# Projection and statistics by half chunks, and the shared feed-forward six slots earlier

## The edit

The projection of a chunk goes by halves. Pairs 0 and 1 (batch 0, whose scans are the slots 0 to 15) are projected in the chunk's own walk at slots 19 and 22, pairs 2 and 3 in the next walk at slots 1 and 4. The statistics go by halves too, at slots 0 and 6 in place of one at slot 12. The feed-forward starts at slot 9. So walk 1 takes 5 tiles in place of 3, walks 2 and 3 take 8 as before, and 11 are left for the end, which has 12 steps before the routed experts join in place of 14. The conv of chunk 2 in walk 0 moves from slots 19 and 22 to 17 and 20. The routing and the stores move two steps, or four slots, earlier.

```diff
-FIRST = 15
+FIRST = 9
-PROJ = {1 + 3 * k: k for k in range(U // 2)}
-STATS = 12
+PROJ_OWN, PROJ_NEXT = {19: 0, 22: 1}, {1: 2, 4: 3}
+STATS = (0, 6)
-CONV_NEXT = {0: (19, 22), 1: (17, 20)}
+CONV_NEXT = {0: (17, 20), 1: (17, 20)}
-BURST = {4 + k: 2 * k for k in range(U // 2)}
-JOIN = 14
+BURST = {2 + k: 2 * k for k in range(U // 2)}
+JOIN = 12
...
+        def projected(c, j):
+
+            if j in PROJ_OWN:
+                return c, PROJ_OWN[j]
+            if j in PROJ_NEXT and c >= 1:
+                return c - 1, PROJ_NEXT[j]
+            return None
...
-                if c >= 2 and j in (21, 22):
-                    rows_r(c - 2, j - 21)
-                if c >= 2 and j in (22, 23):
-                    rows_h(c - 2, j - 22)
+                if c >= 2 and j in (17, 18):
+                    rows_r(c - 2, j - 17)
+                if c >= 2 and j in (19, 20):
+                    rows_h(c - 2, j - 19)
...
+            def roots_rows(f, h):
+                gp.wait_ge(S["rv3"], f * 2 + h + 1)
+                own = rs[:, 0, h * TPC:(h + 1) * TPC]
+                nc.gpsimd.tensor_tensor(own, own, expo[:, 0:TPC], ALU.pow).then_inc(S["sq3"], 1)
...
-                if there(f, 0) and j == STATS + 1:
-                    act.wait_ge(S["nm3"], f + 1)
-                    rows_in(f, 0)
-                    rows_in(f, 1)
-                if (u := tile_at(f, j, IN_T - 4)) is not None and not 0 <= u < 2:
+                if (u := tile_at(f, j, IN_T - 4)) is not None:
+                    act.wait_ge(S["nm3"], (q + u) // TPC + 1)
                     rows_in(f, u)
...
+            def proj_slot(c, j):
+                if (fk := projected(c, j - 1)) is not None:
+                    proj_add(*fk, 5)
+                if c >= 1 and j in STATS:
+                    aggregate(c - 1, STATS.index(j))
+                if c >= 1 and j - 2 in STATS:
+                    mean_term(c - 1, STATS.index(j - 2))
...
             def routing(s):
-                if s == 8:
+                if s == 6:
                     one_hot()
-                elif s == 9:
+                elif s == 7:
                     running_counts()
                     expert_ends()
...
-                if k == 0:
-                    pe.wait_ge(S["ye"], f * 2 + 2)
+                if k % 2 == 0:
+                    pe.wait_ge(S["ye"], f * 2 + k // 2 + 1)
...
-                if s < U // 2:
+                if s < 2:
                     if s == 0:
                         pe.wait_ge(S["r3"], FIRST_END - 2)
                         pe.wait_ge(S["lgc"], FIRST_END - 1)
                     else:
-                        pe.wait_ge(S["x1"], f * U + 2 * s)
-                    proj_pair(NC, f, s)
+                        pe.wait_ge(S["x1"], f * U + 2 * s + 4)
+                    proj_pair(NC, f, 2 + s)
```

More of the change, by code:

```diff
@@ L623, in slot @@
                     split_second(n)
-                if there(c - 1, 0) and j == STATS:
-                    gp.wait_ge(S["rv3"], c)
-                    nc.gpsimd.tensor_tensor(rs[:, 0, :], rs[:, 0, :], expo[:, 0:U], ALU.pow).then_inc(S["sq3"], 1)
+                if c >= 1 and j - 1 in STATS:
+                    roots_rows(c - 1, STATS.index(j - 1))
                 if (u := tile_at(c - 1, j, IN_T - 2)) is not None:
@@ L638, in _ @@
             for s in range(-1, ENDS - 1):
-                if s == 3:
-                    gp.wait_ge(S["rv3"], NC)
-                    nc.gpsimd.tensor_tensor(rs[:, 0, :], rs[:, 0, :], expo[:, 0:U], ALU.pow).then_inc(S["sq3"], 1)
+                if s in (0, 1):
+                    roots_rows(NC - 1, s)
                 if (q := FIRST_END + s + 1) < NT and q - FIRST_END >= 1:
@@ L926, in slot @@
                     nc.scalar.activation(parts_of(k)[0], raw[:, k % 2, :], ACT.Copy).then_inc(S["whi"], 1)
-                if c >= 2 and 19 <= j < 19 + U // 2:
-                    scaled(c - 2, 2 * (j - 19))
-                    scaled(c - 2, 2 * (j - 19) + 1)
+                if c >= 2 and 15 <= j < 15 + U // 2:
+                    scaled(c - 2, 2 * (j - 15))
+                    scaled(c - 2, 2 * (j - 15) + 1)
             unit_z(0)
@@ L990, in end_step @@
                     nc.scalar.activation(flat(aT[:, q % 2, 0, :, :]), PS[:, 6, :], ACT.Copy).then_inc(S["atv"], 1)
-                if s < 3:
-                    rows_in(NC - 2, U - 3 + s)
-                if s == 3:
[L994 to L999, removed]
+                if s == 0:
+                    rows_in(NC - 2, U - 1)
+                if s in (1, 2):
+                    act.wait_ge(S["nm3"], (NC - 1) * 2 + s)
+                    for u in range((s - 1) * TPC, s * TPC):
+                        rows_in(NC - 1, u)
+                if s == 3:
+                    score_tanh(NC - 2)
                 if s == 5:
-                    score_tanh(NC - 2)
-                if s == 7:
                     score_tanh(NC - 1)
-                if s in (6, 7, 8, 9):
+                if s in (4, 5, 6, 7):
                     for u in range(TPC):
-                        scaled(NC - 2 + (s - 6) // 2, (s - 6) % 2 * TPC + u)
+                        scaled(NC - 2 + (s - 4) // 2, (s - 4) % 2 * TPC + u)
             def step5(s):
@@ L1196, in _, with aggregate, mean_term @@
             step_u(0, 0)
-            def aggregate(which, rvs):
-                for u in range(U):
-                    ch.inc(V.bn_aggr(mv[:, which, u, :], st[:, u, :]))
+            def aggregate(f, h):
+                if f >= 1:
+                    v.wait_ge(S["n3"], f * U - (TPC if h == 0 else 0))
                 ch.wait()
[L1203 to L1209, removed]
+                for u in range(h * TPC, (h + 1) * TPC):
+                    ch.inc(V.bn_aggr(mv[:, 0, u, :], st[:, u, :]))
+                ch.wait()
+                V.tensor_scalar(rs[:, 0, h * TPC:(h + 1) * TPC], mv[:, 0, h * TPC:(h + 1) * TPC, 1], EPS, None, ALU.add) \
+                    .then_inc(S["rv3"], 1)
+            def mean_term(f, h):
+                v.wait_ge(S["sq3"], f * 2 + h + 1)
+                own = slice(h * TPC, (h + 1) * TPC)
+                V.scalar_tensor_tensor(nm[:, 0, own], mv[:, 0, own, 0], -1.0, rs[:, 0, own], ALU.mult, ALU.mult) \
+                    .then_inc(S["nm3"], 1)
             def y_out(c, X):
@@ L1229, in scan_tile, with proj_add @@
                                      ALU.mult, ALU.add).then_inc(S["sc"], 1)
[L1231 to L1247, removed]
+            def proj_add(f, k, bank):
+                v.wait_ge(S["o"], f * U + 2 * k + 2)
+                pair = flat(R[:, tok(f, 2 * k):tok(f, 2 * k) + 2, :])
+                V.tensor_tensor(pair, pair, PS[:, bank, :], ALU.add).then_inc(S["x1"], 2)
+                v.wait_ge(S["x1"], f * U + 2 * k + 2)
+                for u in (2 * k, 2 * k + 1):
+                    ch.inc(V.bn_stats(st[:, u, :], Rt(f, u)))
+            def proj_slot(c, j):
[5 more added lines that the diff above has]
+                    mean_term(c - 1, STATS.index(j - 2))
             def score_max(f):
@@ L1307, in slot @@
                         unit_nm(i)
-                if there(c - 1, 0):
-                    proj_slot(c, c - 1, j)
+                proj_slot(c, j)
                 ffn_slot(c - 1, j)
@@ L1340, in one_hot @@
                 v.wait_ge(S["lg8"], U)
+                v.wait_ge(S["wst0"], 16 * (PIECES // 2))
                 ch.link(V.tensor_reduce(mx, LG[:, :, :], axis=AX.X, op=ALU.max))
@@ L1409, in routing @@
             def routing(s):
-                if s == 8:
+                if s == 6:
                     one_hot()
-                elif s == 9:
+                elif s == 7:
                     running_counts()
                     expert_ends()
-                elif s == 10:
+                elif s == 8:
                     places()
                     one_hot_rows(0)
-                elif s == 11:
+                elif s == 9:
                     one_hot_rows(1)
-                elif s == 12:
+                elif s == 10:
                     one_hot_tiles(0)
                     one_hot_tiles(1)
-                elif s == 13:
+                elif s == 11:
                     row_ids()
@@ L1439, in end_step @@
                     y_out(f, 1)
+                    aggregate(f, 0)
+                if s in (1, 2):
+                    mean_term(f, s - 1)
+                if s == 4:
+                    score_end(NC - 2)
                 if s == 6:
-                    score_end(NC - 2)
-                if s == 8:
                     score_end(NC - 1)
@@ L1447, in end_step @@
                                     ALU.subtract).then_inc(S["htl"], 1)
-                if s < U // 2:
[L1449 to L1459, removed]
+                if s < 2:
+                    proj_add(f, 2 + s, 7)
+                if s == 1:
+                    aggregate(f, 1)
                 if (q := FIRST_END + s - 1) < NT:
@@ L1607, in bank_free @@
                     pe.wait_ge(S["a"], (c - 1) * U + u + 1)
```

(34 more changed lines are left out.)

## The program it belongs to

```
h = _layernorm(x) * (1 + ca) + sa
x = x + ga * attn(h)      # layer norm, in_proj to 96, conv of 3, silu, selective scan with 16 states, out_proj, + h
h = _layernorm(x) * (1 + cb) + sb
logits = h @ router_w                                  # 8 experts, the best one is used
shared = silu(h @ shared_gate_w) * (h @ shared_up_w) @ shared_down_w
xr = h * sigmoid(top_logit)
routed = (up(xr) * silu(gate(xr))) @ down_proj[expert] # gate_up_proj[expert]
x = x + gb * (shared + routed)
```

## The kernel as it stood

| | |
|---|---|
| median of 3 runs | 711.65 us (711.33 to 716.96) |
| the profiled execution | 713.52 us, its span 711.7 us |
| busy in the span | PE 594.8, DVE 545.0, POOL 441.7, ACT 337.1 us |
| share of the chain that ended last | PE 52%, DVE 22%, issue 11%, ACT 7%, POOL 5%, DMA 2% |
| mean granted clock of TensorE | 0.951 of full speed |

### Profiler output for the unedited kernel

The page is one execution under the profiler, slowest core; times in us unless marked ns, Lnnn a source line. Parts: engine busy times, 40 slices in busy tenths (PEclk is TensorE's granted clock), DMA queues, the critical chain, the costliest instruction groups (busy, mean ns, idle before and its releaser), DMA issues.

```text
span 711.7 us, 11111 instructions
## 1 busy us (share of the span) xinstructions
PE 594.8 (84%) x3232; PEld 350.2 (49%) x3232; DVE 545.0 (77%) x1075; ACT 337.1 (47%) x706; POOL 441.7 (62%) x444
## 2 busy tenths in 40 slices
PE   4766767877867889988888799799679999999993
PEld 1442444343332345544455456575456666666662
DVE  4878998898878698889998987568846666666663
ACT  0358456688446665568554463453133333333330
POOL 1166786567998689987776782520077766666622
PEclk9899789999987999999999999999899999999998
DMA  7802222324656456454955559913043232222310
GB/s 220 227 1 83 77 80 60 105 77 127 210 167 185 138 159 186 141 172 153 308 176 166 181 171 381 419 54 129 30 118 101 88 88 86 72 85 89 85 32 9
DMA packets 58188, 96.75 MB, mean 136 GB/s; under 512 B 12008, under 2 KB 29683, under 8 KB 57012
## 3 DMA queue, kind: packets, MB, share of 16 engines
q1 hardware_dynamic: 49300, 80.27, 35.3%
q0 software_dynamic: 5616, 14.43, 7.1%
q10 hardware_dynamic: 3216, 1.35, 0.8%
HBM read 70.58 MB, written 26.35 MB: 136 GB/s over the span
## 4 chain that ended last, share of the span: by engine, by line
PE 52%; DVE 22%; issue 11%; ACT 7%; POOL 5%; DMA 2%; SPq 0%; DVEq 0%; POOLq 0%; ACTq 0%
PE PS L1680 9%; PE PS L1681 9%; PE PS L1682 9%; PE PS L1623 5%; DVE WR L1228 5%; DVE PS L1221 4%; PE PS L1687 3%; POOL WR L595 2%; PE PS L1666 2%; PE PS L1524 2%; PE PS L1558 2%; PE PS L1576 2%; PE PS L1566 1%; PE PS L1614 1%; DVE av L1272 1%
## 5 line engine op out<-in xcount | busy, mean ns | idle before, releaser
L595 POOL TENSOR_TENSOR WR<-WR 128x512 f32<-128x512 f32 x96 | 126.6, 1321 | 44.6 <-DVE WR L1228 41.7
L1228 DVE TENSOR_TENSOR_SCAN WR<-WR,PS 128x512 f32<-128x512 f32 x96 | 122.9, 1280 | 12.4 <-issue 5.9
L1623 PE MATMUL PS<-WR,CST 128*128 128x512 f32 x192 | 107.8, 644 | 5.1 <-POOL WR L595 3.0
L848 ACT ACTIVATE WR<-H,WR 128x512 f32<-128x512 f32 x96 | 68.7, 716 | 28.8 <-DVE WR L1228 28.6
L1614 PE MATMUL PS<-WR 96*128 96x512 bf16 x96 | 38.8, 405 | 50.3 <-DVE WR L1228 48.8
L649 POOL DMA_INDIRECT H<-xs,idin x39 | 39.1, 1003 | 60.6 <-DVEq L1406 49.0
L1496 DVE TENSOR_TENSOR av<-sg,PS 128x512 f32<-128x512 f32 x39 | 26.8, 688 | 65.1 <-ACT sg L1014 65.1
L666 POOL DMA_INDIRECT out<-yb,idout x39 | 39.6, 1015 | 50.0 <-DVE yb L1510 31.5
L1221 DVE TENSOR_TENSOR PS<-H,PS 128x512 f32<-128x512 f32 x96 | 65.7, 684 | 1.2 <-PE PS L1614 1.1
L1014 ACT ACTIVATE sg<-PS 128x512 f32<-128x512 f32 x39 | 23.3, 597 | 86.0 <-PE PS L1682 86.0
L1680 PE MATMUL PS<-WR,hT 128*128 x156 | 59.1, 379 | 0.7 <-issue 0.7
(11 more groups left out here) (258 smaller groups left out, 1533.8 us busy)
## 6 DMA issues: line engine op xcount, KB each, us to landing
WR<-crows SPq DMA_DIRECT2D x64, 192.0 KB, 3.3
WR<-wsp SPq DMA_DIRECT2D x8, 1536.0 KB, 14.5
WR<-crows SPq DMA_DIRECT2D x64, 128.0 KB, 3.3
WR<-in_L_ffn_gate_up_proj SPq DMA_DIRECT2D x32, 256.0 KB, 3.3
wsp<-yb SPq DMA_DIRECT2D x24, 256.0 KB, 2.1
wsp<-WR SPq DMA_DIRECT2D x24, 256.0 KB, 2.1
WR<-crows SPq DMA_DIRECT2D x64, 64.0 KB, 3.5
WR<-in_L_ffn_down_proj SPq DMA_DIRECT2D x16, 256.0 KB, 3.1
```

The source lines that it names most:

```text
L595: nc.gpsimd.tensor_tensor(g[:, k % 2, :], hs[:, k % NH, :], cs[:, k % NCS, :], ALU.mult).then_inc(S["g"], 1)
L848: nc.scalar.activation(dA[:, k % 2, :], dl(c, X), ACT.Exp, scale=Apar[:, i:i + 1]) \
L1228: V.tensor_tensor_scan(hs[:, k % NH, :], dA[:, k % 2, :], PS[:, i % 2, :], state[:, i:i + 1], ALU.mult, ALU.add).then_inc(S["sc"], 1)
L1623: T.matmul(PS[:, 3, :], ident, g[:, (c * NTILE + i) % 2, :], start=(i in (0, NA)), stop=(i in (NA - 1, NTILE - 1))).then_inc(S["y"], 1)
```

## On the chip

New time over old: 1.0159, so slower.

The changed kernel takes 725.35 us (median of 5 runs, 721.56 to 726.59) against 711.65 us (median of 5 runs, 711.33 to 717.36): a ratio of 1.0159 with a 95% interval of 1.0128 to 1.0190, so it is slower, by 1.6%. The profiled execution took 721.56 us, the shortest of the five, and has a span of 719.5 us.

What follows compares the result with a forecast made beforehand. TensorE was taken to bound the end steps, and scans through VectorE, GpSimd and TensorE in turn the walks. 711.65 - 14 (end) + 4 (walk 1) + 3 (walk 0) = 704.7 us; predicted 705 us, range 699 to 711.

Steps and rivals of the forecast that it cites:

- The end loses two steps and gives back 14 us: End: two steps fewer ahead of the routing, 13.1 us or 15.7 us with the stalled step, taken as 14 us gained.
- Two feed-forward tiles in walk 1 cost 4 us: Walk 1, slots 9 to 14: feed-forward tiles lengthen these six slots from about 21 to 25 us, 4 us lost.
- Walk 0 loses 3 us for two projection pairs: Walk 0: each pair adds 0.68 us of adding and twice 0.42 us of statistics on VectorE, 3 us in all.
- In walks 1 to 3 the work only changes places: Walks 1 to 3: projection and statistics work only changes places, with no cost put into the sum.
- The strongest other side: Walk 1 already full: each moved tile costs 6.5 us; with walk 0's 3 us, 16 us against 14, about 714 us.

## Looking back

### Why the prediction was wrong

The prediction was 705 us, with 14 us gained in the end, 4 us lost in walk 1 and 3 us lost in walk 0. The kernel took 725.35 us. The main cause: taking projection and statistics by halves costs about 12 us all by itself. With halves alone, and the feed-forward and the end as before, the kernel took 723.8 us against 711.75 us (ratio 1.017), as much as the whole change (1.016). The step that failed is the one that put nothing for the halves in walks 1 to 3. The sum had 4 us there, and they became 13.0 us longer in the trace. Taken one at a time, halving the statistics made them 7.2 us longer, the early feed-forward on top of the halves 5.6 us (walk 1), and the projection by halves 0.6 us shorter.

- **The end loses two steps and gives back 14 us: right.** It became 12.6 us shorter, from 287.8 to 275.2 us. Of that 3.9 us come from the two projection pairs that left it and 8.7 us from the moved tiles.
- **Two feed-forward tiles in walk 1 cost 4 us: about the size, by luck.** They cost 5.6 us there (85.8 us with halves alone, 91.4 us with the tiles too and the second half's statistics three slots earlier). But the prediction put the cost into slots 9 to 14, from 21 to 25 us, and these took 22.1 us before and 21.4 us after. Walk 1 lost 5.5 us in slots 0 to 8 (at a granted clock of 0.77 against 0.94) and 2.1 us in slots 15 to 23. It had also taken the slow stretch from 200 to 220 us of the kernel before for slots with the first tiles in them; by the starts of the scans slots 9 to 14 ran from 195.9 to 218.0 us and TensorE's first tile came behind them, so they were slow, at a clock of 0.77, without a tile.
- **Walk 0 loses 3 us for two projection pairs: the right place, a third to a half of the size.** It lost 8.3 us in this trace, and 5.7 us in two others with the same walk 0, of kernels that differ only later. VectorE has the 3 us of work and waits 2.5 us more for TensorE's products. Something that the prediction had in the diff and did not price comes with it: the projection took slots 19 and 22, so the conv of chunk 2 went to 17 and 20, and on ScalarE its copy, waiting 5.1 us, stood ahead of the exponential that VectorE needed and waited 3.5 us for. With only these two exchanged the kernel took 720.7 us, but two traces at the same granted clock (0.88 in slots 18 to 23), one with each order and otherwise alike, differ by 0.7 us there. Most of the rest of the 8.3 us goes with a lower clock in these slots, 0.83.
- **In walks 1 to 3 the work only changes places: for the projection right in the sum, wrong walk by walk.** With the own-walk projection alone, walk 1 shrank by 2.9 us, walk 2 grew by 4.0 us and walk 3 shrank by 1.6 us. Work of the same length is not worth the same in two slots: the slots 19 to 23 that the additions went to took 4.5 us more in walk 2, and the slots 8 to 12 that they left gave back 1.2 us there against 3.7 us in walk 3. Walk 3 has neither the preparation of a next chunk nor GpSimd's gated work in those slots, and in walk 2 slots 8 to 12 stood at a granted clock of 0.91 against 1.00 before; which of the two keeps walk 2 from giving back was not isolated.
- **Halving the statistics had no term in the sum at all: this is where the step failed.** Alone it took 721.1 us against 713.5 us (ratio 1.010, 1.004 to 1.016), the largest single part, and walks 1 to 3 were 7.2 us longer. A root of four columns takes 1.02 us on GpSimd and one of eight 1.65 us, and the first now stands in slots in which GpSimd has no idle time. One such root more in walks 1 to 3, with nobody waiting for it, cost 0.4% (0.1 to 0.65), but in its trace the slots around the root took no longer. VectorE's share at slot 6, four aggregations and an addition stretched to 1.0 us, cost nothing (713.0 against 713.4 us). How halving costs what it does stays open.
- **The strongest other side, a moved tile that costs in walk 1 what it cost in the end, 6.5 us: wrong mechanism.** The kernel did become slower, but the two tiles together cost 5.6 us in walk 1, less than the 8.7 us that they gave back in the end.

Part of the loss goes with the clock. The kernel before took 717.0 and 718.1 us in runs with a mean granted clock of 0.941 and 709.2 us in one of 0.957. The changed kernel's runs lie at 0.941 to 0.948, where the average of the kernel before was 0.952. By those runs the difference in clock is worth up to 4 us of the 13.7 us, as an estimate (8.4 us for 0.016 of clock, and 0.007 between the kernels); whether the waits lowered the clock, or the clock made the waits, was not tried. The kernel with halved statistics alone has a mean granted clock of 0.82 in walk 1 and 0.96 in walk 2, where the kernel before has 0.86 and 0.98. So the clock remains a rival to the queues for a part of what the halves cost.

What stays open: 1.0% for the statistics and 0.3% for the projection make 1.3%, and both together cost 1.7%, which the intervals allow. And the order of the mean term, moved two slots later, gave nothing by itself (722.8 us) although it took away 6.5 us of VectorE's waits, while together with ScalarE's order the kernel came to 718.2 us (ratio 1.005), with runs from 714.6 to 726.2 us.

### What to carry to other kernels

Before work is called neutral because only its slot changes, look up for each slot which engine has no idle time in it, and charge the work where that engine is the one it lands on. Splitting a short step in two does not halve the parts (a root of four columns took 1.02 us, one of eight 1.65 us) and adds a round trip through queues that are served in order, so it needs a term in the sum as much as a large operation does. A wait that the trace names is not yet a price: take away what it waits for and see whether the slots behind it take the time back, as they did here (5.0 us less in one slot, 6.5 us more in four others). And set the granted clock of the stretch beside what a single trace says of a few slots: the same walk 0 took 106.7 us in one trace and 104.1 us in another.

### What the runs showed of the hardware

A short VectorE addition from SBUF to SBUF on 128x4 took 0.14 us when it started ahead of GpSimd's operation and 0.93 to 1.08 us when it started 0.2 to 0.4 us after it; it ended 23 to 27 ns after GpSimd's operation in each of six cases in the kernel with halved statistics. The 128x512 scan (one input in SBUF, one in PSUM) took 1.28 us in all 96 cases beside GpSimd's work. The Trainium skill, page "SBUF — State Buffer", section "Who interferes with whom", says that VectorE and GpSimd share one pair of ports, that it is taken for a whole instruction by the one that issues first, and that the other "fully blocks"; it counts tensor_scalar in its two-port modes among the operations that take it. The trace agrees, with the ends 0.02 us apart.

Stretched to about 1.0 us in three walks, together with four aggregations, the addition left the time as it was (ratio 0.9992, 0.9966 to 1.0019).
